# Decoder layer on one core: causal masks by 32x32 tiles, maxima by row group, argmax by marks

## The edit

Five things. (1) The mask is added by sixteen 32x32 matmuls per set of four banks instead of one wide matmul per bank; the keys' mask is a set of its own in front of the score products instead of a part of the `shift` matmul. (2) `max_rows` turns the maxima for all four row groups, ScalarE copies them to `mrow`, and 32 small matmuls with `pick` subtract them by head; `max_by_head` on VectorE and `shift` go. (3) The argmax by `max` and `max_index` becomes a maximum, a comparison that marks the places by rank, and a maximum of the marks. (4) The expert marks (`choose`) move from VectorE's next round to behind `partners` in the same one, and read float marks instead of integer indices. (5) ScalarE's `exp_affinity` comes behind `cross_keys_values`, and `by_head` is split in two with the copy of the maxima between.

```diff
+            def masked(r_, mask_):
+
+                strip = slice(32 * r_, 32 * r_ + 32)
+                for c in range(4):
+                    mm(quad[32 * c:32 * c + 32, r_, :], ident_b[strip, strip],
+                       mask_[strip, SQ * (c % 2):SQ * (c % 2) + SQ].unsqueeze(1).broadcast_to((32, 512 // SQ, SQ)),
+                       start=True, stop=False, tile_position=(32 * r_, 32 * c))
+
             def max_scores(g):
...
                 for r_ in range(4):
                     free(g, f"max_scores{r_}")
-                    half_ = slice(64 * (r_ % 2), 64 * (r_ % 2) + 64)
-                    mm(quad[:, r_, :], ii[half_, :, :].rearrange("p b k -> p (b k)"), negq_b[half_, :],
-                       start=True, stop=False, tile_position=(64 * (r_ % 2), 0))
+                    masked(r_, mask_q)
...
             def max_rows(g):
...
                 for j in range(J):
-                    for b in range(2):
-                        last = mm(BANK["max_rows"][64 + 32 * b:96 + 32 * b, j * SQ:(j + 1) * SQ],
+                    for r_ in range(4):
+                        last = mm(BANK["max_rows"][32 * r_:32 * r_ + 32, j * P:(j + 1) * P],
                                   mt[g.par][:, j, :, :, :].rearrange("p t r i -> p (t r i)"),
-                                  ident_b[:, 64 * b:64 * b + 64], start=True, stop=True,
-                                  tile_position=(0, 64 + 32 * b))
+                                  ident_b[:, :], start=True, stop=True, tile_position=(0, 32 * r_))
...
             def scores(g):
...
                 for r_ in range(4):
                     free(g, f"scores{r_}")
+                    masked(r_, mask_k)
...
                             mm(quad[64 * b:64 * b + 64, r_, 256 * j:256 * j + 256],
                                qk[g.par][strip, 1, own], ex[g.par][strip, :, 0, own],
-                               start=j == 0, stop=False, tile_position=(32 * r_, 64 * b))
-                wait(pe, dv_s, g.n, "x")
-                for r_ in range(4):
-                    mm(quad[:, r_, :], pick[:, r_, :, :].rearrange("p b k -> p (b k)"),
-                       shift[g.par][:, :, :, :].rearrange("p j i q -> p (j i q)"), start=False, stop=True
-                       ).then_inc(*pe_a.done(f"s{r_}"))
+                               start=False, stop=False, tile_position=(32 * r_, 64 * b))
+                wait(pe, ac_f, g.n, "row")
+                for i in range(4):
+                    for b in range(2):
+                        for r_ in range(4):
+                            strip = slice(32 * r_, 32 * r_ + 32)
+                            last = mm(quad[64 * b:64 * b + 64, r_, :].rearrange("p (j h q) -> p j h q", j=J, h=4)[:, :, i, :],
+                                      pick[strip, i, :], mrow[g.par][strip, :, b, :],
+                                      start=False, stop=i == 3, tile_position=(32 * r_, 64 * b))
+                            if i == 3 and b == 1:
+                                last.then_inc(*pe_a.done(f"s{r_}"))
...
+            def max_rows(g):
+
+                wait(ac, pe_a, g.n - 2, "s3")
+                wait(ac, pe_s, g.n, "m")
+                cp(mrow[g.par][:, :, :, :].rearrange("p j b q -> p (j b q)"), BANK["max_rows"][:, 0:J * P]
+                   ).then_inc(*ac_f.done("row"))
...
                 stage(g, 4, x1_turned)
+                stage(g, 2, cross_keys_values)
                 stage(g, 6, exp_affinity)
-                stage(g, 2, cross_keys_values)
                 stage(g, 2, max_high)
                 stage(g, 4, cross_queries)
                 stage(g, 0, ctx_turned)
-                stage(g, 1, by_head)
+                stage(g, 1, by_head, range(0, 2))
+                stage(g, 2, max_rows)
+                stage(g, 1, by_head, range(2, 4))
...
-            def max_by_head(g):
-
-                first(dv, g, s_zero, 5)
-                wait(dv, pe_a, g.n - 2, "s3")
-                wait(dv, pe_s, g.n, "m")
-                v.tensor_tensor(shift[g.par][64:128, :, :, :],
-                                BANK["max_rows"][64:128, 0:J * SQ].rearrange("p (j q) -> p j q", j=J)
-                                .unsqueeze(2).broadcast_to((64, J, 4, SQ)),
-                                own_i[64:128, :].unsqueeze(1).unsqueeze(3).broadcast_to((64, J, 4, SQ)),
-                                ALU.mult).then_inc(*dv_s.done("x"))
...
-                for j in range(J):
-                    v.max(mx8[g.par][:, j, :], af[g.par][:, j, :]).then_inc(*dv_r.done(f"g{j}"))
+                v.tensor_reduce(best[g.par][:, :], af[g.par][:, :, :], AX.X, ALU.max).then_inc(*dv_r.done("g"))
 
             def largest_at(g):
 
+                wait(dv, dv_r, g.n - 2, "f")
+                wait(dv, dv_r, g.n, "g")
+                for j in range(J):
+                    v.scalar_tensor_tensor(at8[g.par][:, j, :], af[g.par][:, j, :], best[g.par][:, j:j + 1],
+                                           rank8[:, :], ALU.is_equal, ALU.mult).then_inc(*dv_r.done(f"i{j}"))
+
+            def first_of_them(g):
+
                 wait(dv, dv_r, g.n - 2, "o")
-                for j in range(J):
-                    wait(dv, dv_r, g.n, f"g{j}")
-                    v.max_index(ix8[g.par][:, j, :], mx8[g.par][:, j, :], af[g.par][:, j, :]
-                                ).then_inc(*dv_r.done(f"i{j}"))
+                wait(dv, dv_r, g.n, "i1")
+                v.tensor_reduce(lead[g.par][:, :], at8[g.par][:, :, :], AX.X, ALU.max).then_inc(*dv_r.done("f"))
 
             def choose(g):
 
-                wait(dv, dv_r, g.n, "i1")
+                wait(dv, dv_r, g.n, "f")
                 wait(dv, dv_r, g.n - 2, "pr")
                 wait(dv, pe_r, g.n - 2, "rank")
-                v.scalar_tensor_tensor(ohb[g.par][:, 0:J, :], ix8[g.par][:, :, 0:1].broadcast_to((P, J, E)),
-                                       float(E - 1), iota8.unsqueeze(1).broadcast_to((P, J, E)), ALU.min,
+                v.scalar_tensor_tensor(ohb[g.par][:, 0:J, :], lead[g.par][:, :].unsqueeze(2).broadcast_to((P, J, E)),
+                                       1.0, rank8[:, :].unsqueeze(1).broadcast_to((P, J, E)), ALU.max,
                                        ALU.is_equal).then_inc(*dv_r.done("o"))
...
                 stage(g, 5, weighted_turned)
-                stage(g, 8, choose)
                 stage(g, 5, inverse)
...
                 stage(g, 7, scaled_scores)
-                stage(g, 4, max_by_head)
                 stage(g, 7, affinities)
...
                 stage(g, 2, rotate)
+                stage(g, 7, largest)
                 stage(g, 6, y_sum)
-                stage(g, 7, largest)
                 stage(g, 7, largest_at)
                 stage(g, 2, partners)
+                stage(g, 7, first_of_them)
+                stage(g, 7, choose)
                 stage(g, 0, stats_x)
```

More of the change, by code:

```diff
@@ L207, in decoder_kernel @@
         nkf = sb("nkf", [P, SQ])
[L208 to L213, removed]
+        mask_q = sb("mask_q", [P, 3 * SQ], BF16)
+        mask_k = sb("mask_k", [P, 3 * SQ], BF16)
+        own32 = sb("own32", [P, 2, 4])
+        own_s = sb("own_s", [P, 4])
         wop = sb("wop", [P, D])
-        pick = sb("pick", [P, 4, 2, SQ], BF16)
-        shift = two("shift", [P, J, 4, SQ], BF16)
+        pick = sb("pick", [P, 4, SQ], BF16)
+        mrow = two("mrow", [P, J, 2, SQ], BF16)
         ident_b = sb("ident_b", [P, P], BF16)
@@ L278, in decoder_kernel @@
         zn = two("zn", [P, J])
-        mx8 = two("mx8", [P, J, 8])
-        ix8 = two("ix8", [P, J, 8], U32)
+        best = two("best", [P, J])
+        at8 = two("at8", [P, J, E])
+        lead = two("lead", [P, J])
+        rank8 = sb("rank8", [P, E])
         ohb = two("ohb", [P, J + 1, E], BF16)
@@ L338, in decoder_kernel @@
         ac_l = stage_steps("act_norm_x", "n")
-        ac_f = stage_steps("act_front", "xT | V0 V1 | x0 x1 x2 x3 | hi")
+        ac_f = stage_steps("act_front", "xT | V0 V1 | x0 x1 x2 x3 | hi | row")
         ac_a = stage_steps("act_exp", "e0 | e1")
@@ L344, in decoder_kernel @@
         dv_f = stage_steps("dve_front", "q1 q2 k1 k2 | sh")
-        dv_s = stage_steps("dve_maxima", "m0 | m1 | x")
+        dv_s = stage_steps("dve_maxima", "m0 | m1")
         dv_a = stage_steps("dve_attention", "ot | rd | tr")
         dv_t = stage_steps("dve_cross", "x1 | b0 b1 a0 a1 | mt | y1")
-        dv_r = stage_steps("dve_route", "w0 w1 | b0 b1 a0 a1 | ab | af | g0 g1 | i0 i1 | o | al | rk | tot | pr | sl | si")
+        dv_r = stage_steps("dve_route", "w0 w1 | b0 b1 a0 a1 | ab | af | g | i0 i1 | f | o | al | rk | tot | pr | sl | si")
         po_l = stage_steps("pool_norm_x", "eps pow")
@@ L577, in _ @@
                 "x_turned": [(dv_t, "mt", -3), (ac_t, "A", -5), (ac_t, "cT", -1), (ac_f, "xT", -1)],
-                "x1_turned": [(ac_f, "V1", 3), (dv_t, "y1", -1), (dv_s, "x", 1), (ac_t, "Q2", -1),
+                "x1_turned": [(ac_f, "V1", 3), (dv_t, "y1", -1), (ac_f, "row", 1), (ac_t, "Q2", -1),
```

(72 more changed lines are left out.)

## The program it belongs to

```python
# self-attention (q, k after rotation)
scores = einsum('bhqd,bhkd->bhqk', q, k) / sqrt(8)
scores = where(triu(ones(S, S), k=1), finfo.min, scores)
attn = softmax(scores)                      # then attn @ v, output projection, x + ...
...                                         # cross-attention without softmax, x + layernorm(...)
# experts (8, hidden width 512)
aff = x @ centroids.T
assign = argmax(aff, axis=1)
out = onehot(assign) . gated(expert outputs)  # x + ...
```

## The kernel as it stood

| | |
|---|---|
| time, median of 3 (lowest to highest) | 596.09 us (594.23 to 596.82) |
| profiled execution: its time, its span | 598.3 us, 596.5 us |
| busy share of the span: TensorE, VectorE, ScalarE, GpSimd | 90%, 86%, 77%, 71% |
| granted TensorE clock, mean | 0.965 |
| instructions of TensorE matmul, VectorE, ScalarE, GpSimd | 7917, 1857, 1230, 820 |

### One profiled run, no edit

One profiled execution on the slowest core, in us unless ns is written; L12 is line 12 of the kernel. 1 busy time (PEld: TensorE's weight loads), 2 busy tenths in 40 slices (PEclk: granted clock), 3 DMA queues, 4 the chain that ended last, 5 costly groups with the idle time before them and its releaser, 6 DMA issues. The chain is left out here.

```text
span 596.5 us, 24901 instructions
## 1 busy us (share of the span) xinstructions
PE 536.5 (90%) x7917; PEld 419.1 (70%) x7949; DVE 513.0 (86%) x1857; ACT 456.7 (77%) x1230; POOL 421.8 (71%) x820
## 2 busy tenths in 40 slices
PE   4788899999999999999999999988568999999993
PEld 2456576766666666666767666666357999999993
DVE  2887989999999999999999999998757777777772
ACT  2766587888778888778877888776438899999992
POOL 3333489988889888988899888987874455554553
PEclk9989899999999999999999999999758999999997
DMA  5521011112311122212311112101022222222210
GB/s 175 66 69 29 12 56 39 56 58 76 89 57 56 57 82 84 56 56 61 93 52 39 38 51 63 31 21 31 16 76 62 79 76 68 71 75 63 74 51 9
DMA packets 55182, 35.35 MB, mean 59 GB/s; under 512 B 14976, under 2 KB 50433, under 8 KB 55056
## 3 DMA queue, kind: packets, MB, share of 16 engines
q1 hardware_dynamic: 50160, 24.44, 15.3%
q0 software_dynamic: 4320, 8.66, 4.3%
q10 hardware_dynamic: 576, 0.66, 0.4%
HBM read 24.46 MB, written 9.74 MB: 57 GB/s over the span
## 5 line engine op out<-in xcount | busy, mean ns | idle before, releaser
L1846 POOL DMA_INDIRECT out<-yo,rb x71 | 69.8, 983 | 68.9 <-DVE yo L1673 65.5
L982 ACT ACTIVATE ex<-qk,cf 128x512 f32<-128x512 f32 x128 | 81.9, 718 | 0.0
L1814 POOL DMA_INDIRECT expert_rows<-pay,sli x64 | 65.6, 1024 | 22.8 <-issue 15.5
L904 PE MATMUL side<-w,hT 128*128 x568 | 76.6, 278 | 2.2 <-DVE hT L1455 1.9
L1307 DVE TENSOR_REDUCE mx<-quad 128x16 f32<-128x1024 f32 x64 | 73.5, 1187 | 1.5 <-PE quad L667 1.4
L904 PEld LDWEIGHTS side<-w,hT 128*128 128x128 f32 x568 | 70.2, 194 | 3.0 <-issue 3.0
L998 ACT ACTIVATE prob<-quad 128x1024 f32<-128x1024 f32 x64 | 62.1, 1024 | 5.4 <-PE quad L705 5.4
L719 PE MATMUL side<-prob,vau 128*32 128x64 f32 x2048 | 41.8, 223 | 8.8 <-issue 4.3
L1445 DVE TENSOR_SCALAR xh<-rb 128x128 f32<-128x128 f32 x71 | 25.2, 357 | 24.3 <-issue 24.3
L719 PEld LDWEIGHTS side<-prob,vau 128*32 128x32 f32 x2048 | 32.5, 110 | 15.6 <-issue 10.8
L1095 ACT COPY w1b<-w 128x512 f32 x71 | 43.5, 613 | 0.0
(11 more groups left out here) (240 smaller groups left out, 1633.8 us busy)
## 6 DMA issues: line engine op xcount, KB each, us to landing
rb<-expert_rows SPq DMA_DIRECT2D x71, 68.0 KB, 1.8
xin<-in_x SPq DMA_DIRECT2D x32, 128.0 KB, 2.6
cin<-in_ctx SPq DMA_DIRECT2D x32, 128.0 KB, 3.1
xr<-in_x SPq DMA_DIRECT2D x32, 128.0 KB, 2.2
w<-in_w1t SPq DMA_DIRECT2D x8, 256.0 KB, 3.4
w<-in_w2t SPq DMA_DIRECT2D x8, 256.0 KB, 3.5
out<-yo,rb POOLq DMA_INDIRECT x71, 2.3
expert_rows<-pay,sli POOLq DMA_INDIRECT x64, 2.7
```

The source lines that it names most:

```text
L904: last = mm(YB[u][:, 0:D], hT[u][:, c, :], w2[:, bass.ds(e, 1), c, :], start=c == 0, stop=c == FC - 1)
L982: act(ex[g.par][:, i, :, :].rearrange("p a t -> p (a t)"), qk[g.par][:, :, :].rearrange("p a t -> p (a t)"), ACT.Copy, scale=own4[:, i:i + ...
L1814: v.indirect_dma_start(out=rows, out_offset=bass.IndirectOffsetOnAxis(ap=sli[g.par][:, j:j + 1], axis=0), in_=pay[g.par][:, j, :], in_offs ...
L1846: v.indirect_dma_start(out=o_rows, out_offset=bass.IndirectOffsetOnAxis(ap=number, axis=0), in_=yo[b.c % 4][:, :], in_offset=None, bounds_ ...
```

## Forecast, written ahead of the run

VectorE set the pace with TensorE close behind, then TensorE would: 12.56 - 0.62 + 0.25 is 12.2 us; with new waits, 0.3 us over 32 groups gives 10 us, so 586 us, between 573 and 600.

## Measured

The edit saved 0.93% of the run time.

The kernel takes 591.57 us (median of 6, 590.66 to 593.20) against 596.56 us before on the same chip: ratio 0.9907, 95% interval 0.9882 to 0.9932. That is faster by 5 us, half of the forecast 10; the gain is under 1%, but the interval lies clear of no change. The profiled executions have spans of 596.5 us before and 590.8 us after.

What follows compares the result with a forecast made beforehand.

Steps and rivals of the forecast that it cites:

- VectorE would lose 1.2 us of its round: VectorE's round of 12.56 us: 694 ns product by head gone, expert marks from 699 to about 175 ns, 1.2 us less.
- the argmax was even: Argmax on VectorE: trades small operations for small ones, taken as even.
- The masks by 32x32 tiles would take 0.4 us a set: TensorE's masks: sixteen 32x32 products estimated at 0.4 us a set, 0.2 less for one set and 0.4 more for another.
- The strongest way to the slower side: bf16 masks' column tiles do not run together: 0.85 us a set, TensorE's round 13.0 us, kernel 609 us; slower 0.18.
- The 32 small products would cost as much as the four wide ones: TensorE: thirty-two 32x64 products replace four full ones of 0.81 us; 32 in the weighted sum took 0.65, about even.
- The 0.81 us in the forecast: TensorE: time given for the four full products that thirty-two 32x64 products replace.
- TensorE would become the limit: After VectorE's relief TensorE sets the round: 12.56 - 0.62 + 0.25 is 12.2 us.
- New waits were foreseen: Some new waits in the round, taken in between the 12.2 us limit and the gain of 0.3 us a round.
- the last step: Whole kernel: 0.3 us a round over 32 groups gives 10 us.
- a wait of 0.62 us: TensorE's wait before the weighted sum, ending with VectorE's rotation, should go: 0.62 us less a round.
- 0.25 us of work: TensorE's round: 0.25 us added to the 12.56 us in reaching 12.2 us.

## Afterwards

### Why the prediction was right in direction and twice too large

The kernel got 0.93% faster (interval 0.68 to 1.18%). What shortened its rounds is that work left VectorE, for which TensorE had waited: the expert marks fell from 699 to 175 ns, the product by head of 694 ns went away, and TensorE's waits for VectorE ahead of the weighted sum, 8.1 us in 25 waits over the rounds, vanished. It got only half as much faster as forecast because TensorE lost about as much in new places: stops in its instruction stream, which cost 7.2 us over the rounds, and 4.4 us of longer waits for the maxima's low part (the smaller of the two bf16 parts in which they travel, made on GpSimd). With the argmax by marks and the moved expert marks alone the time fell by 0.55% (0.25 to 0.86%), with the tiled masks and the row-group maxima alone by 0.34% (0.10 to 0.58%): the parts add up.

Point by point:

- VectorE would lose 1.2 us of its round. Right as a sum of its operations, and the argmax was even (0.79 us before, 0.745 after). Its busy time, 97.64 and 91.86 us of 100 in rounds of 12.22 and 11.96 us, fell by about 0.9 us a round.
- The masks by 32x32 tiles would take 0.4 us a set, and tiles in different rows and columns run together. Right: sixteen matmuls of 512 columns took 0.36 to 0.37 us from their start to the next group, where four of 512 columns on the whole array took 0.88. The strongest way to the slower side, that the column tiles run one after another, did not come about. The Trainium skill (TensorEngine Tiling (Array Packing), Tiling Modes) states that the array's tiles work independently, sixteen of them at 32x32; the trace agrees, with these 0.36 to 0.37 us.
- The 32 small products would cost as much as the four wide ones. Wrong: they took 0.47 us from their start to the next group, the wide ones 0.88. The 0.81 us in the forecast was the time of three recorded matmuls, since the record of the fourth was missing in that trace. The idle 0.16 us ahead of them was the missing matmul, and the scores with the new key mask and the subtraction fell from 1.93 to 1.78 us a round instead of growing.
- TensorE would become the limit. Right: with the query mask's sixteen matmuls issued twice the kernel took 12 us longer, 0.32 us in the median round. New waits were foreseen, at under 0.1 us a round, and one grew: TensorE waited 6.7 us in 18 rounds for the maxima's low part from GpSimd, where it had waited 2.3 us.
- The size failed in the last step, 0.3 us a round over 32 groups giving 10 us. The median round did get shorter by 0.26 us, from 12.22 to 11.96 us; over 29 rounds that is 7.5 us. But the mean round gave only 0.09 us, 2.7 us in all. The rest went to long rounds, above all those where TensorE stopped in the midst of the score products. Five stops show 3.5 us of idle time, and the stretch from the query mask to the end of the products lost 7.2 us over its median; behind the longest stop the granted clock was at its lower level, 0.50 (a group of four matmuls took 1.91 us for 1.03). The kernel before had no stop in this stretch.
- That the median round came so near the forecast was luck. The forecast took away a wait of 0.62 us, read in one round and nearly the longest; its mean was 0.32 us. And it added 0.25 us of work, where the median round lost about 0.2 us of it, mostly at the subtraction. The two errors nearly cancelled.
- The mean round can be added up: 0.28 us less of waiting at the weighted sum, 0.15 less in the scores, 0.14 more in query mask and products with the stops, 0.06 more for turning the maxima, 0.15 more of waiting for their low part. That is 0.08 us less, where 0.09 was measured.
- The stops come from how densely the change packs TensorE's instructions. With the query mask back at four wide matmuls, all else as changed, no stop of more than 0.3 us was left in the rounds, the mean round fell to 12.00 us, and the kernel took 589.4 us, 1.41% under the kernel before (interval 0.91 to 1.91%), although a set of four wide matmuls takes 0.17 us longer than the sixteen small ones. With twelve matmuls added to that kernel at another place in each round, so that TensorE had as many instructions as in the changed kernel, there was one stop and the time was 588.7 us, again 1.41% under before (1.10 to 1.71%). So the number of instructions alone is not the cause, the dense stretch is: from the weighted sum through the mask to the end of the products TensorE takes 116 matmuls and 116 loads in 3.2 us.
- The traces make these stops waits for instructions. The instructions came in packets of 16,384 bytes, 256 to a packet: 15 packets more for 1,920 more matmuls and as many loads. All 27 stops of 0.3 us and more in the rounds of the changed kernel and five variants of it stand at the same place in a packet's 256 (193 to 195 behind a multiple), and they end 2.2 to 2.8 us after a packet started. In the changed kernel TensorE reached that place 64 times: six times 1.0 to 1.8 us after a packet's start, and there it stopped (the five stops and one of 0.15 us); 58 times 2.1 us or more after it, and there it did not. This fits eight matmuls added once, which moved three stops by eight and removed others: what counts is how soon behind a packet the place is reached. What starts a packet, the traces do not say.

So the tiled query mask brought no time of its own: it saved 0.12 us in the median round, in a place where TensorE then waited for the maxima, and in the mean round its stops made the stretch 0.07 us longer than the wide mask does (1.73 for 1.66 us). That it cost the kernel 2 to 3 us is likely but not settled: both kernels with the wide mask lie 1.41% under the kernel before and the change 0.93%, and the intervals (0.91 to 1.91%, 1.10 to 1.71%, and 0.68 to 1.18% for the change) reach into each other. Nor is it settled where all the gain lies: of the 5.7 us between the two profiled executions the rounds gave 2.7, the set-up 1.2 and the time behind the rounds 1.8, and the new marks alone gave 1.2 us in the rounds and 2.2 behind them.

### What to carry to other kernels

Splitting a wide matmul into many small tiles can cut TensorE's time, but weigh how many instructions then stand close together: look in the trace for idle time of TensorE in the midst of a group, put down to "issue", that the program gives no reason for, and compare the whole group's time with that of other rounds, since the idle time here was only half of the loss. Before a gap put down to "issue" is taken for a wait, count the records: as many matmuls as loads should be there. When a gain per round is multiplied by the rounds, take the median and the mean of many rounds from the trace, not one round, and ask which engine waits next once the busiest is relieved. Undo the parts of a change one at a time, since a part can bring nothing, or take back what another brings.

### What the runs showed of the hardware that was not expected

A `scalar_tensor_tensor` of sixteen elements took 699 ns with 32-bit integer marks behind the transpose and 175 ns with float marks at its new place; which of the two, the type or the place, made it slow was not separated.

TensorE can stop for 0.3 to 1.4 us amid matmuls without a semaphore in the way. All 27 such stops in the rounds stood 193 to 195 instructions behind a multiple of 256, the number in one packet of the instruction queue, and ended 2.2 to 2.8 us after the start of a packet. In the longest one of the changed kernel no DMA moved data (share 0.00 from 112.9 to 114.2 us); the packet had come at 111.4 us.

After that stop of 1.35 us the granted clock read 0.78 and then 0.50 in the next stretches, while TensorE was busy again. After stops of 1.33 us (with `max`, `max_index` and the expert marks as before) and 1.39 us (with eight more matmuls) it stayed at 1.00. In the kernel before it read 0.50 from 68 to 70 us, behind a wait of 2.46 us that ended at 65.8 us.
